# The causal mask moved from TensorE to VectorE, the two passes of the first attention reordered, and the second attention's queries projected once

**Profile.** The page is one execution under the profiler, slowest core; times in us unless marked ns, Lnnn a source line. Parts: engine busy times, 40 slices in busy tenths (PEclk is TensorE's granted clock), DMA queues, the critical chain, the costliest instruction groups (busy, mean ns, idle before and its releaser), DMA issues. The chain is left out here.

```text
span 6068.0 us, 102753 instructions
## 1 busy us (share of the span) xinstructions
PE 5663.3 (93%) x34089; PEld 3003.0 (49%) x34089; DVE 4292.1 (71%) x9755; ACT 3842.7 (63%) x8213; POOL 2913.7 (48%) x2774
## 2 busy tenths in 40 slices
PE   8999999779998899999999989999999999987868
PEld 3444444422222566666666634444444444455558
DVE  4555555167886787777787678888888888867655
ACT  2444444246666677777777667777777777755436
POOL 1224325457777776777777533233223323324458
PEclk9999999889999999999999999999999999999979
DMA  2001101221110111111111100000000000013133
GB/s 48 22 22 31 34 15 41 69 60 43 38 33 11 50 35 33 39 32 41 43 49 44 39 21 11 13 20 11 13 20 11 13 20 11 11 44 117 48 99 94
DMA packets 303983, 219.50 MB, mean 36 GB/s; under 512 B 27858, under 2 KB 279508, under 8 KB 302948
## 3 DMA queue, kind: packets, MB, share of 16 engines
q1 hardware_dynamic: 289332, 182.64, 11.3%
q0 software_dynamic: 12544, 29.71, 1.4%
q10 hardware_dynamic: 1584, 0.59, 0.0%
HBM read 97.24 MB, written 73.87 MB: 28 GB/s over the span
## 5 line engine op out<-in xcount | busy, mean ns | idle before, releaser
L3887 PE MATMUL a_scores_ps<-a_kT,a_q_mixed 128*128 128x512 f32 x2048 | 1046.4, 593 | 3.7 <-ACT a_probs L3699 3.1
L3897 PE MATMUL a_acc_ps<-a_probsT,a_v_post 128*128 128x512 f32 x2048 | 1042.8, 592 | 0.4 <-DVE a_probsT L3792 0.4
L3699 ACT ACTIVATE a_probs<-a_scores_ps,a_neg_max 128x512 f32<-128x512 f32 x1024 | 702.5, 686 | 429.7 <-DVE a_neg_max L3782 420.1
L3782 DVE TENSOR_REDUCE a_neg_max<-a_scores_ps 128x1 f32<-128x512 f32 x1024 | 692.9, 677 | 199.8 <-PE a_scores_ps L3887 194.4
L3792 DVE STREAM_TRANSPOSE a_probsT<-a_probs 128x512 f32<-128x512 f32 x1024 | 715.6, 699 | 136.6 <-PE a_acc_ps L3897 112.2
L3704 ACT ACTIVATE a_probs<-a_probs,a_inv_sum 128x512 f32<-128x512 f32 x1024 | 727.6, 711 | 0.8 <-DVE a_inv_sum L3787 0.8
L3100 DVE TENSOR_REDUCE a_neg_max<-a_pair_ps 128x2 f32<-128x1024 f32 (+3 forms) x512 | 417.7, 824 | 354.9 <-PE a_pair_ps L3196 348.2
L2905 ACT ACTIVATE a_probsT<-a_pair_ps 128x1024 f32<-128x1024 f32 (+3 forms) x512 | 358.9, 703 | 484.0 <-PE a_pair_ps L3209 466.7
L3897 PEld LDWEIGHTS a_acc_ps<-a_probsT,a_v_post 128*128 128x128 f32 x2048 | 389.0, 190 | 490.9 <-issue 488.8
L3887 PEld LDWEIGHTS a_scores_ps<-a_kT,a_q_mixed 128*128 128x128 f32 x2048 | 384.4, 190 | 476.6 <-issue 439.9
L3648 POOL TENSOR_TENSOR a_q_mixed<-a_qT,a_pre 128x512 f32<-128x512 f32 x248 | 250.0, 1040 | 760.1 <-PE a_scores_ps L3887 760.1
(11 more groups left out here) (420 smaller groups left out, 11800.7 us busy)
## 6 DMA issues: line engine op xcount, KB each, us to landing
f_v_even<-f_v_odd SPq DMA_DIRECT2D x224, 130.0 KB, 2.4
a_v<-a_v_rows SPq DMA_DIRECT2D x256, 64.0 KB
f_x_tiles<-routed_x SPq DMA_DIRECT2D x72, 193.0 KB
attention_out<-a_s_out SPq DMA_DIRECT2D x48, 256.0 KB, 2.3
routes_y_rows<-a_zeros SPq DMA_DIRECT2D x32, 256.0 KB
a_parts<-routes_y_rows SPq DMA_DIRECT2D x32, 256.0 KB, 3.5
f_x<-x_after SPq DMA_DIRECT2D x32, 256.0 KB, 2.7
f_gx<-x_after SPq DMA_DIRECT2D x32, 256.0 KB
```

What stands on the lines that cost most here:

```text
L3699: act.activation(probs[:, n % NPR, :], scores_ps[n % NS][:], ACT.Exp, bias=neg_max[:, n % NS:n % NS + 1], scale=1.0, accum_out=row_sum[:, ...
L3782: dve.tensor_reduce(neg_max[:, n % NS:n % NS + 1], scores_ps[n % NS][:], AX.X, ALU.max, negate=True).then_inc(max_ready, 1)
L3887: pe.matmul(scores_ps[n % NS][:], q_mixed[:, g % 2, i].rearrange("f a q -> f (a q)"), kT[:, par, :], start=True, stop=True).then_inc(score ...
L3897: pe.matmul(acc_ps[par][:], v_post[:, g, i, :], probsT[:, g % NT, i, :], start=(p == 0), stop=(p == U - 1)).then_inc(products_done, 1)
```

**Old kernel.**

- time, median of 3 runs (lowest to highest): 6051.7 us (6048.09 to 6058.16)
- the profiled execution: its time, its span: 6069.92 us, 6068.0 us
- TensorE busy (PE): 5663.3 us, 93%
- VectorE busy (DVE): 4292.1 us, 71%
- ScalarE busy (ACT): 3842.7 us, 63%
- GpSimd busy (POOL): 2913.7 us, 48%
- mask product (line 3183), first to last start: 20.4 to 1054.9 us
- second pass (line 3209), first to last start: 88.8 to 1097.7 us
- second attention's scores (line 582), first to last start: 1261.8 to 1958.4 us

**Computes.**

```python
def _L0_attn_ref(x, Wq, Wk, Wv, Wo):          # 16 heads of width 8
    q = (x @ Wq.T).reshape(Bx, Tx, H, dk)      # k and v alike
    ...
    scores = jnp.einsum('bthd,bshd->bhts', q, k) / math.sqrt(dk)
    causal_mask = jnp.triu(jnp.ones((Tx, Tx), dtype=bool), k=1)
    scores = jnp.where(causal_mask, jnp.float32(-jnp.inf), scores).astype(jnp.float32)
    attn = jax.nn.softmax(scores, axis=-1)
    out = jnp.einsum('bhts,bshd->bthd', attn, v).reshape(Bx, Tx, D)
    return out @ Wo.T

def _L1_attn_ref(x, Mq, Mk, Mv):               # 8 heads of width 64; a plain reshape splits the heads
    q = (x @ Mq).reshape(B, H, C, K)           # so one "head" holds 64 rows of x, each cut in 8 pieces
    k = (x @ Mk).reshape(B, H, C, K)
    v = (x @ Mv).reshape(B, H, C, V)
    scores = jnp.einsum('bhqk,bhck->bhqc', q, k).reshape(B * H, C, C)
    att = jax.nn.softmax(scores / jnp.sqrt(jnp.float32(K)), axis=1)
    ...
```

**Modification.** In the first attention the bf16 mask product on TensorE goes. VectorE instead adds a mask table while it reduces: `tensor_tensor_reduce` takes scores and table, adds them, scales by -1 and accumulates the minimum. It takes one half of the pair, so there are two per step, with a wait for the step before (they write a common scratch tile). The second pass moves to the end of the step on TensorE and the exponentials to the end of the step on ScalarE; the first pass takes the other pair of row groups than before. In the second attention, the queries of the next batch are projected in four products instead of eight, two pieces at a time on 128 partitions, and eight DMAs per batch copy each half to the other 64 partitions; the tile is laid out by piece, so the scores read it with a stride.

```diff
@@ second attention
-    ahead = Ahead(nc, ctx, "a1", {"ident": [P, P], "wq": [D, S, 2, W], "wk": [D, 2, 2, 2, W], "wv": [D, D]})
+    ahead = Ahead(nc, ctx, "a1", {"ident": [P, P], "wq": [D, S // 2, 2, W], "wk": [D, 2, 2, 2, W], "wv": [D, D]})
-    Q_AT = {3: 0, 4: 1, 5: 2, 6: 3, 7: 4, 8: 5, 11: 6, 12: 7}
+    Q_AT = {5: 0, 6: 1, 7: 2, 8: 3}
-        q = sb("q", [P, 2, G, S, W])
+        q = sb("q", [P, 2, S, G, W])
+        def slot(s, half):
+            return s if half == 0 else s ^ 1
+            def move_q(b, buf, m):
+                sp.wait_ge(q_ready, b.of(S // 2, m + 1))
+                for half in range(2):
+                    here, there = slice(half * W, half * W + W), slice((1 - half) * W, (1 - half) * W + W)
+                    sp.dma_start(q[there, buf, 2 * m + 1], q[here, buf, 2 * m]).then_inc(q_moved, 16)
                 following.load(sp, n - 1)
+                if n <= LAST - 1:
+                    for m in range(S // 2):
+                        move_q(j.plus(1), (n + 1) % 2, m)
-            def keep_q(b, buf, s, bank):
-                act.wait_ge(q_projected, b.of(S, s + 1))
-                act.activation(q[:, buf, :, s, :], grouped(bank), ACT.Copy,
+            def keep_q(b, buf, m, bank):
+                act.wait_ge(q_projected, b.of(S // 2, m + 1))
+                act.activation(q[:, buf, 2 * m].rearrange("p g t -> p (g t)"), bank[:], ACT.Copy,
                                scale=1.0 / math.sqrt(W)).then_inc(q_ready, 1)
@@ scores
-                    pe.wait_ge(q_ready, j.of(S, S))
+                    pe.wait_ge(q_ready, j.of(S // 2, S // 2))
+                    pe.wait_ge(q_moved, j.of(16 * S, 16 * S))
...
-                                     q[rows_of, n % 2, g].rearrange("p s t -> p (s t)"), start=True, stop=True)
+                                     q[rows_of, n % 2, :, g, :], start=True, stop=True)
@@ first attention
     def place_first(s):
         t, p, c, rp = place(s)
-        return t, p, NC - 1 - c, 1 - rp
+        return t, p, NC - 1 - c, rp
@@ ScalarE, body
                 for s in range(STEPS):
-                    if has_scoresT(n):
-                        exps(j, n, s)
...
+                    if has_scoresT(n):
+                        exps(j, n, s)
@@ VectorE, row_max
-                dve.tensor_reduce(neg_max[:, t, c, at:at + 33:32], ring[pair_of(n, 2 * s)][:, :, 0:m], AX.X, ALU.max,
-                                  negate=True).then_inc(max_ready, 1)
+                if n >= 0 or s >= 1:
+                    dve.wait_ge(max_ready, b.of(STEPS, s))
+                for a in range(2):
+                    last = dve.tensor_tensor_reduce(masked[:, a, 0:m], ring[pair_of(n, 2 * s)][:, a, 0:m],
+                                                    past_mask[:, T - m:T], -1.0, -NEG_BIG, ALU.add, ALU.min,
+                                                    accum_out=neg_max[:, t, c, at + 32 * a:at + 32 * a + 1])
+                last.then_inc(max_ready, 1)
@@ VectorE, body: keep_outT of the batch before goes ahead of row_max instead of behind it
@@ TensorE
-            def mask_scores(j, n, s):
-                t, p, c, rp = place_first(s)
-                for a in range(2):
-                    pe.matmul(ring[pair_of(n, 2 * s)][:, a, c * P:(c + 1) * P], ident16[:], mask16[:], start=True,
-                              stop=False, skip_group_check=True)
...
-                                     k[r:r + 32, buf, t, p, 0:(c + 1) * P], start=False, stop=True,
-                                     skip_group_check=True)
+                                     k[r:r + 32, buf, t, p, 0:(c + 1) * P], start=True, stop=True)
@@ TensorE, body
                     if has_scores(n):
                         pair_free(j, n, 2 * s)
-                        mask_scores(j, n, s)
-                    if has_scores(n):
                         scores(j, n, s)
-                    if has_scoresT(n):
-                        pair_free(j, n, 2 * s + 1)
-                        scoresT(j, n, s)
                     g, odd = divmod(s - 1 - PV_LAG, 2)
...
+                    if has_scoresT(n):
+                        pair_free(j, n, 2 * s + 1)
+                        scoresT(j, n, s)
```

More of the change, by code:

```diff
@@ L165, in paired_attention_weights @@
     S, W = 8, 64
-    ahead = Ahead(nc, ctx, "a1", {"ident": [P, P], "wq": [D, S, 2, W], "wk": [D, 2, 2, 2, W], "wv": [D, D]})
+    ahead = Ahead(nc, ctx, "a1", {"ident": [P, P], "wq": [D, S // 2, 2, W], "wk": [D, 2, 2, 2, W], "wv": [D, D]})
     ident, wq, wk, wv = ahead.take("ident wq wk wv")
     ahead.loads = [(ident[:], dram["ident"]), (wv[:], dram["L1_Mv"])]
-    ahead.loads += [(wq[:, :, twice, :], dram["L1_Mq"].rearrange("d (s w) -> d s w", s=S)) for twice in range(2)]
+    ahead.loads += [(wq[:], dram["L1_Mq"].rearrange("d (m a w) -> d m a w", a=2, w=W))]
     k_columns = dram["L1_Mk"].rearrange("d (rho half a w) -> d rho half a w", rho=2, half=2, a=2)
@@ L331, in paired_attention_phase @@
         pads = sem("pads")
-        q_projected, q_ready = sem("q_projected"), sem("q_ready")
+        q_projected, q_ready, q_moved = sem("q_projected"), sem("q_ready"), sem("q_moved")
         k_projected, k_ready = sem("k_projected"), sem("k_ready")
@@ L581, in scores @@
                     rows_of = slice(half * W, half * W + W)
-                    last = pe.matmul(scores_ps[s % 2][:, half, :],
+                    last = pe.matmul(scores_ps[s % 2][:, half, :].rearrange("p (s t) -> p s t", s=S),
                                      k[rows_of, n % 2, rho, g].rearrange("p a t -> p (a t)"),
-                                     q[rows_of, n % 2, g].rearrange("p s t -> p (s t)"), start=True, stop=True)
+                                     q[rows_of, n % 2, :, g, :], start=True, stop=True)
                 last.then_inc(scores_ready, 1)
@@ L601, in products @@
                     last = pe.matmul(out_ps[four][32 * m:32 * m + 32, :], v[:, buf, 2 * rho + r, s, :],
-                                     probs[:, rho, r, :, s, :], start=(rho == 0 and r == 0),
+                                     probs[:, rho, r, :, slot(s, r), :], start=(rho == 0 and r == 0),
                                      stop=(rho == 1 and r == 1))
@@ L605, in products, with project_q @@
                     last.then_inc(products_done, 1)
-            def project_q(b, s, bank):
-                pe.matmul(bank[:], wq[:, s].rearrange("d a w -> d (a w)"), rows.xT[:], start=True,
+            def project_q(b, m, bank):
+                pe.matmul(bank[:], wq[:, m].rearrange("d a w -> d (a w)"), rows.xT[:], start=True,
                           stop=True).then_inc(q_projected, 1)
@@ L642, in misc_use @@
                     project_k(b, 1, misc[0])
-                if s == 3 and nxt:
+                if s == 5 and nxt:
                     pe.wait_ge(k_ready, b.of(4, 1))
-                if s == 4 and nxt:
+                if s == 6 and nxt:
                     pe.wait_ge(k_ready, b.of(4, 2))
[L647 to L653, removed]
+                if s in (7, 8) and nxt:
+                    pe.wait_ge(q_ready, b.of(S // 2, Q_AT[s - 2] + 1))
                 if s in Q_AT and nxt:
@@ L657, in misc_use @@
                     if nxt:
-                        pe.wait_ge(q_ready, b.of(S, Q_AT[s - 2] + 1))
+                        pe.wait_ge(q_ready, b.of(S // 2, Q_AT[s - 2] + 1))
                     elif n == LAST:
@@ L665, in misc_use @@
                 if s in (13, 14) and nxt:
-                    pe.wait_ge(q_ready, b.of(S, Q_AT[s - 2] + 1))
+                    if n >= 1:
+                        pe.wait_ge(s_ready, j.of(2, OUT_AT[s - 4] - 1))
+                    else:
+                        pe.wait_ge(q_ready, b.of(S // 2, Q_AT[s - 6] + 1))
                     project_k(b, K_AT[s], misc[s % 2])
@@ L2706, in causal_attention_phase @@
         ident = sb("ident", [P, P])
-        ident16 = sb("ident16", [P, P], BF16)
-        mask = sb("mask", [P, P])
-        mask16 = sb("mask16", [P, P], BF16)
+        past_mask = sb("past_mask", [P, T], BF16)
+        masked = sb("masked", [P, 2, T], BF16)
         w_q, w_k = sb("w_q", [D, 2, P]), sb("w_k", [D, 2, P])
@@ L2744, in causal_attention_phase @@
         misc = ps("misc")
-        weights, tables = sem("weights"), sem("tables")
+        weights = sem("weights")
         q_projected, q_ready = sem("q_projected"), sem("q_ready")
@@ L2767, in causal_attention_phase @@
         dve_chain, route_chain = sem("dve_chain"), sem("route_chain")
-        loads = [(ident[:], dram["ident"]), (mask[:], dram["causal"]), (w_q[:], dram["L0_wq"]),
+        loads = [(ident[:], dram["ident"]), (s_out[:].rearrange("p c d -> p (c d)"), dram["causal"]), (w_q[:], dram["L0_wq"]),
                  (w_k[:], dram["L0_wk"]), (w_v[:], dram["L0_wv"]), (w_out[:], dram["L0_WoT"]),
@@ L3084, in _ @@
             dve.wait_ge(weights, 16 * len(loads))
-            dve.tensor_copy(ident16[:], ident[:])
-            dve.tensor_copy(mask16[:], mask[:]).then_inc(tables, 1)
```

(12 more changed lines are left out.)

**Outcome.** Faster: a run takes 1.3% less time than it did.

The changed kernel took 5976.1 us (median of 4 runs, 5964.31 to 5983.48), beside 6052.3 us for the kernel before (4 runs): a ratio of 0.9872, 95% interval 0.9851 to 0.9893. It is 76 us faster, where 180 us had been forecast. The profiled execution took 5969.5 us.

What follows compares the result with a forecast made beforehand. The prediction took TensorE to bound the first attention (57.80 of 60 us busy) and to be 94% busy in the second. 6,052 less 160 less 20 gave about 5,872 us, 8 times in 10 within 5,780 to 5,980.

Steps and rivals of the forecast that it cites:

- the first attention's term: First attention: 63 us per batch become about 53, over 16 batches 160 us off.
- its own term: Second attention: four of eight query projections go, 36 us over 16 batches, of which 20 us were taken.
- Step 1: First attention, TensorE: 1,024 mask multiplications of 145 ns, about 149 us, all lie on its path and are removed.
- Step 2: First attention: second pass runs beside the next step's first pass; VectorE's added cost and later exponentials eat the freed wait.
- the freed wait: First attention: the second pass's 113.1 us wait for the row maxima on VectorE, which the new order was to relieve.
- Step 3: First attention, VectorE: two reductions of about 687 ns per step add 6 to 7 us per batch, rising to 42 us.
- the case in which the change makes the kernel slower: First attention, VectorE: two-operand reduction at half the plain rate, some 66 us per batch, about 6,085 us; slower 0.08.
- Step 4: Second attention, TensorE: four of eight query projections go, 0.56 us each, 36 us over 16 batches, 20 taken.
- The discount for score steps that also wait for exponentials: Second attention: only 20 of 36 us counted, since score steps also wait for the exponentials.

**Why the gain was less than half of the forecast.**

The measured outcome was 5976 us, 76 us faster; 5872 us had been forecast, 180 us faster. The direction was right. Of the missing 104 us, the first attention's term is the whole: it fell 119 us short, and the second attention gave 16 us more than its own term.

**The main cause of the outcome.** The first attention gives 41 us (6017.1 us with the second attention's change alone, 5976.1 us with everything), where 160 us had been forecast. The mask's work on TensorE is gone, but in the loop of both passes TensorE's busy time fell by only 78 us (966 to 888 us) and its idle time rose by 52 us (43 to 95 us), so that the loop became 26 us shorter. The new idle time is waits for the readers of the ring. A first pass may write its slot only when the exponentials of the second pass two steps earlier have read it, and a second pass only when VectorE has taken the row maxima out of the first pass of the step before. Before, TensorE's multiplications stood idle for 19 us for the row maxima. With the mask moved and the old order kept it is 102 us, and the loop takes 1,005 us instead of 1,010. With the new order it is 76 us for ScalarE's exponentials, ahead of the first pass of every second step or so, and the loop takes 983 us. (The profile's sums of these waits, 113, 309 and 267 us, also hold waits of the weight loads while multiplications ran.) Halving the exponentials (a kernel that leaves half of them out) took 31.5 us off, so the wait for ScalarE is on the path. Halving the row maxima took off nothing (5973.4 us), with a slightly lower clock that may hide a small gain.

**Step 1, "all 149 us of the mask products lie on TensorE's path": wrong, and the main error.** With the mask moved alone, in the old order, 28.6 us came off (6017.1 to 5988.5 us). About 25 us of them lie in the one batch that runs the first pass alone (68 us became 43). There the mask products had kept the passes of neighbouring steps from running side by side, and the durations show TensorE at the lower of its two clock levels (1.2 and 2.4 GHz) throughout; how much each cost is not separated. The 16 batches with a second pass gained 5 us. Two things were missed. The 145 ns of a mask product are time with a product under way and not time taken from others: of the 135 us of mask products in the loop, another product was on record in 84 us, and only 51 us were theirs alone. And a busy TensorE was read as the limit, but the steps were also bound by a chain: scores, row maximum, second pass. The mask products filled time that the chain would have left idle: with the mask moved and the old order kept, TensorE's busy time in the loop fell by 82 us (966 to 884) and its idle time rose by 78 us (43 to 121). Part of that is the slower reduction, 0.09 us per step; how much is not separated (an estimate gives 20 us).

**Step 2, "the second pass then runs beside the first pass of the next step, and the slower maxima and the later exponentials cost no more than the freed wait" (the second pass's, for the row maxima): wrong.** The traces show two passes together and the next two one after the other, before and after alike; a first pass covered more than half of the second in 302 of 480 steps before and in 266 after. A first pass that waits for the exponentials starts only when the second pass it was to run beside has ended. The prediction priced the exponentials' shorter time together with VectorE's added cost, at the freed wait of 113 us. But the multiplications had stood idle for only 19 us of that, and the idle time did not shrink, it grew. To see it the prediction had to follow the exponentials through two steps of the ring (second pass, exponentials of up to 1.02 us, first pass). The new order was worth about 12 us (5988.5 to 5976.1 us; the two intervals overlap). It was forecast that 63 us per batch would become 53; they became 61.4 (983 us over 16), and the busy time alone, 888 us, is 55.5 us per batch.

**Step 3, VectorE's cost: right in rate, overstated in sum.** The two-operand reduction took 688 ns for 512 columns, the same as the plain one (687), so the case in which the change makes the kernel slower did not arise. VectorE's busy time in the loop rose from 543 to 581 us, 2.4 us per batch and not 6 to 7: a step's two reductions took 0.09 us more than the one had, not 0.15 to 0.2, as the second starts while the first one's result is still being read out.

**Step 4, the second attention: right in mechanism, 20 us forecast, 36 measured.** The change of the second attention alone took 36 us off (6053.2 to 6017.1 us), all of the busy time of the four products dropped per batch (4 times 16 times 0.56 us). The discount for score steps that also wait for exponentials was not needed.

**How the gain divides.** In the order in which the parts were added, 36 us came with the second attention, about 29 us with moving the mask, and about 12 us with the new order. These steps end at the changed kernel itself, so that their sum, 77 us, is no separate proof of the 76 us. A part of the shortfall may be the clock: the granted clock in the loop went from 0.99 to 0.97, that is from about 20 to 59 us at the lower level, an estimate of about 20 us lost. No run isolates it.

**What to carry to other kernels.**

When an engine is 95% busy and still has a wait inside its loop, two things can bind at once, and work taken off it is worth only what the chain leaves: follow each slot of the ring through its reader before pricing. Two readings help to size it: the engine's busy time without the instructions that go (here 51 us less, not 135), and a wait split into that of the weight loads and that of the multiplications (here 19 us of 113). When an order is changed to relieve one wait, list what every other use of the ring then waits for, over as many steps as the ring has slots. And two changes that only work together (here the order and the mask's removal) are priced as a pair, since one of them alone may cost far more than it gives: with the new order but the mask products left on TensorE the kernel took 6,498 us.

**What was not expected of the hardware.**

- With the mask products between the passes in the new order, TensorE's granted clock was 0.80 over 1,444 us although it was busy 98% of the time, and in single stretches it was at the lower of its two levels (1.2 GHz) with no idle time at all:

```profile
396.00:400.00 4.00, 4.00 (x10) 1.33 (x12) 0.18 (x1) 1.02 (x1) 0.41 (x1) 0.50 1.01 296
```

  In that stretch nothing but 32-row passes, one at a time, and mask products ran. The Trainium skill's page "TensorE: Matmul & The Clock Gate", "The HAM clock gate", says that the lower level is the default and comes back with idleness, and that activity releases it. This trace does not agree that idleness is needed: busy time was 4.00 of 4.00 us, and the clock was at the lower level.
- In the changed kernel the first batch, with the first pass alone, ran at a granted clock of 0.68 (20 to 80 us). For the same stretch of the kernel before the profile gives 1.00, but that can't be right (and 0.68 is too high for the same reason, if less so, with a first change at 32 us): the first change of level that the trace of the kernel before holds is at 99 us, and the passes took as long as those at the lower level. Here are the first passes of 512 columns, from 20 to 88 us of the kernel before, from 396 to 400 us of the kernel with the mask back in the new order (granted clock 0.50), and from 100 to 900 us of the kernel before. Behind the first bar stand the busy time and the mean ns of one; the stretch of the changed kernel comes first:

```profile
20.00:80.00 60.00, 53.80 (x212) 24.61 (x216) 38.94 (x164) 7.76 (x10) 2.32 (x5) 0.68 0.26 52
...
L3196 PE MATMUL a_pair_ps<-a_k,a_q 32*128 32x512 f32 x32 | 16.6, 1136 | 0.0
...
L3209 PE MATMUL a_pair_ps<-a_k,a_q 32*128 32x512 f32 x4 | 2.1, 1136 | 0.0
...
L3196 PE MATMUL a_pair_ps<-a_k,a_q 32*128 32x512 f32 x396 | 111.6, 640 | 0.0
```

  So before, the whole first batch ran at the lower level with its passes one at a time between mask products, although TensorE was busy in all of it. With the mask gone, passes of neighbouring steps ran side by side and part of the batch was at the upper level, and it took 43 to 48 us instead of 68. That is where most of the 28.6 us of the moved mask lie; overlap and clock are not separated. A granted clock ahead of the first level change of a trace has to be checked against durations.

- The eight copies of q by DMA per batch, 128 KB each, landed in a median of 2.3 us and doubled the DMA share of the second attention's stretch (0.13 to 0.28 in 1,300 to 1,500 us) without a wait for them that the profile shows.
